# A macaron transformer block on one core: the first stage reordered over VectorE, ScalarE and GpSimd, its maxima spread over nine steps

## The chip, the core and the metric

The kernel runs on one core of one Trainium2 chip, written against its engines directly: five instruction streams (TensorE, VectorE, ScalarE, GpSimd, and SyncE, which issues most DMAs), ordered by semaphores that the program sets and waits on by hand. The metric is the time of one execution on the device, in microseconds; less is better. Before the change the median of three runs is 3564.64 us.

## The reference

The input is x of shape (4, 2048, 256), four sequences of 2048 tokens, float32. Three residual steps follow one another:

```
x = x + 0.5 * ffn(layernorm(x))
x = x + attention(layernorm(x))
x = x + 0.5 * ffn(layernorm(x))
```

The feed-forward part mixes each token with the one ahead of it in the sequence, once with mu_r and once with mu_k, then gives `sigmoid(xr @ W_r.T) * (relu(xk @ W_k.T)**2 @ W_v.T)`. Attention has 16 heads of 16 dimensions, Q, K and V with biases, rotary position products on Q and K (`q * cos + rotate_half(q) * sin`), a full softmax over 2048 keys, and an output projection with bias. Layernorm has no weights; eps is 1e-5.

## The kernel before

**Three stages.** Stage 1 runs over 16 chunks of 512 tokens (four per sequence) and does the first feed-forward part and, one chunk later, the layernorm, Q, K, V and rotary products of attention. Stage 2 runs over 64 heads (`n`; the sequence is `n % 4`, the head of it `n // 4`). Stage 3 is the second feed-forward part over 16 chunks. All tokens stay in SBUF (`xres`).

**One step of stage 1.** `step1` of each engine (step c) handles chunk c's feed-forward, chunk c - 1's attention part, and prepares chunk c + 2. The order on TensorE is written out in its `step1` (line 991): K product (`product_k`, line 930), transposes of chunk c + 1 (`next_transpose`, line 866), R product (`product_r`, line 873), transposes of attention's normalised chunk, Q and K products (line 963), V product (line 873) and the value product (`value`, line 873). Transposes land in `t_ps` (banks 0 and 1) and `v_ps` (6, 7), K as well as Q and K products in `k_ps` (2, 3), R and V in `r_ps` (4, 5), the value product in `v_ps`.

VectorE (line 786) does, in order: statistics of chunk c + 2 (`statistics`, lines 664 to 672), the token mix of c + 1 (`mix`, lines 694 to 704), the normalisation of c + 2 (line 678), the rotary cosine products and sums of c - 1 (`rotate`, lines 751 to 758), V plus its bias (line 768), gate product and residual sum of c (`combine`, lines 714 and 717), statistics of the sum, and its normalisation for attention. GpSimd (line 452) does variance plus eps and the power -0.5 (lines 427, 429), the rotary sine products (line 439), and the low halves (line 446). ScalarE evacuates PSUM (lines 537 to 576) and makes the high halves (line 583): Q and K are stored in DRAM as a rounded high part and the rest, the low part, so that single-pass matmuls of stage 2 keep their precision. `rotate` waits until the whole Q/K store of the chunk before has landed (`qk_st`). The steps 2 to 13 run in a hardware loop of three turns with four steps each.

**Stage 2.** Each head needs the maximum of every score row ahead of the softmax: 32 pairs of matmuls (line 902) of 128 queries by two blocks of 512 keys, each pair reduced by VectorE (`maximum`, line 727). The negated maxima are split in two on GpSimd (lines 469, 471), transposed (line 1026), copied by ScalarE (line 605) and stored by SP into two extra rows of the Q slot (line 363), so that the score product (line 1038) subtracts them. ScalarE takes the exponential (line 635) and TensorE adds the values (line 1053). A head has 16 steps of 128 keys; four units of maxima ride in each step, for the head after (`max_units`, line 55): 32 units (half) of head n + 1, then 32 of head n + 2. `shift_step` (line 80) puts the transpose of the shift three steps after the last maximum.

**Maxima ahead of the heads.** All of head 0 and half of head 1 come first: `first_maxima` weaves 26 pairs into steps 14 to 16 of stage 1, in the two banks of `t_ps`, and the other 6 pairs and 16 pairs of head 1 follow the stage (lines 824 to 828).

**Loads for a head.** `load_head` (line 347) issues nine DMAs on SP's queue: Q and K parts twice, into partitions 0 and 64, and the values (`vsl`, line 356), rows of 16 numbers (64 bytes). All nine count on one semaphore, `head_ld`, on which the first maximum of the head waits. `first_load` (line 365) does it for a sequence's first head; that of sequence 0 is issued at step 14. The slots of Q and K share SBUF with tiles of stage 1: slot 0 is its own, the others lie over tiles of the attention part.

Of the kernel before, what the change touches and what calls it, by code (L numbers as in the profile page):

```python
# [18 lines left out]

F32 = mybir.dt.float32  # L20
# [30 lines left out]
HALF_UNITS = UNITS // 2  # L51
# [3 lines left out]
def max_units(n, step):  # L55

    todo = [(1, u) for u in range(HALF_UNITS, UNITS)] + [(2, u) for u in range(HALF_UNITS)]
# [18 lines left out]
EARLY_STEP = CHUNKS - 2  # L76
EARLY_PAIRS = 8 + 10 + 8


def shift_step(n):  # L80

    return max_done(n) + 3
# [29 lines left out]
def macaron(nc, x, wqkv_t, bqk, bv2, wp_t, pb, wr_t, wk_t, wv_t, mu, cos, sin, ident, out):  # L112
# [8 lines left out]
    with ctx:  # L121
# [17 lines left out]
        eps = sb("eps", [P, CT])  # L139
# [6 lines left out]
        xn = sb("xn", [P, CT, DIM])  # L146
        xnT = sb("xnT", [P, 2, KO, 1 + CHUNK])
        xk = sb("xk", [P, 2, KO, CHUNK])
        xr_even = sb("xr_even", [P, KO, CHUNK])
# [15 lines left out]
        q_slot, k_slot = [sb("q_slot0", [P, SEQ])], [sb("k_slot0", [P, SEQ])]  # L165
# [3 lines left out]
        xn2 = sb("xn2", [P, CT, DIM], F32, early)  # L169
        x2T = sb("x2T", [P, KO, CHUNK], F32, early)  # L170
# [5 lines left out]
        high = sb("high", [P, 4, CHUNK], F32, early)  # L176
        vout = sb("vout", [P, CT, DIM], F32, early)
# [3 lines left out]
        for b in range(1, BATCH):  # L181
# [17 lines left out]
        class Ffn:  # L199
            def __init__(self, n):  # L200
# [3 lines left out]
                self.rstd = sem(f"rstd{n}")  # L204
                self.xn = sem(f"xn{n}")
# [23 lines left out]
        bn_a, stats_a, veps_a, rstd_a, xn_a = (sem(n) for n in ("bn_a", "stats_a", "veps_a", "rstd_a", "xn_a"))  # L229
# [10 lines left out]
        qk_st, v_st = sem("qk_st"), sem("v_st")  # L240
        QK_ST, V_ST = 2 * PARTS * 16, 16


        LOADS = 9
        ONES_LD, SHIFT_LD = 2 * 16, 2 * 16
        head_ld = [sem(f"head_ld{b}") for b in range(BATCH)]
        pad_s = sem("pad_s")
# [34 lines left out]
        def at(i, j):  # L282

            return BCHUNKS * i + j, i + j // BCHUNKS, j % BCHUNKS

        def ffn_steps(eng, step, tail):

            step(0, 0)
            step(0, 1)
            with eng.Fori(0, CHUNKS // BCHUNKS - 1) as i:  # L290
                for j in range(2, 2 + BCHUNKS):
                    step(i, j)
            for j in range(2, 4 + tail):
                step(CHUNKS // BCHUNKS - 1, j)

        def inner(i, j):

            return not isinstance(i, int)

        def has(i, j, d):  # L300
            return inner(i, j) or 0 <= BCHUNKS * i + j + d < CHUNKS

        def carries_maxima(i, j):
            return not inner(i, j) and BCHUNKS * i + j >= EARLY_STEP

# [13 lines left out]
        def _(sp):  # L319
# [13 lines left out]
            def store_v(i, j):  # L333
                c, b, q = at(i, j)
                sp.wait_ge(vout_s, 2 * c + 2)
                sp.dma_start(v_chunks[:, bass.ds(CT * c, CT), :], vout[:, :, :]).then_inc(v_st, 16)

            def store_qk(i, j):
                c, b, q = at(i, j)
                sp.wait_ge(high_s, c + 1)  # L340
                sp.wait_ge(low_s, c + 1)
                for a in range(2):
                    for part, of in ((0, high[:, 2 * a:2 * a + 2, :]), (1, rot[:, a, :, :])):
                        sp.dma_start(qk_scr[b, a, part, :, :, q * CHUNK:(q + 1) * CHUNK].rearrange("r p n -> p r n"),
                                     of).then_inc(qk_st, 16)

            def load_head(h, b):
# [3 lines left out]
                for half in (0, TILE):  # L351
# [4 lines left out]
                sp.dma_start(vsl[:, b, :, 0:HD],  # L356
                             v_scr[b * SEQ:(b + 1) * SEQ, bass.ds(h * HD, HD)].rearrange("(k p) d -> p k d", p=P)
                             ).then_inc(head_ld[b], 16)
# [820 lines left out]
```

## Time and profile before

| | us |
|---|---|
| median of 3 runs (3559.85 to 3567.16) | 3564.64 |
| the profiled execution's own time | 3538.91 |
| its span | 3537.1 |
| TensorE busy | 3387.7 (96%) |
| VectorE busy | 3005.0 (85%) |
| ScalarE busy | 2415.6 (68%) |
| GpSimd busy | 596.9 (17%) |
| mean granted TensorE clock | 0.977 |

The profile is of one execution. PE is TensorE (PEld its weight loads), DVE VectorE, ACT ScalarE, POOL GpSimd, SP SyncE (SPq its DMA issues); L717 is line 717 of the kernel. The granted clock is a share of full speed. An instruction that waits for a port or for memory counts as busy, so a long one may be a delayed one. In a timeline row, what stands in brackets is the idle time of the engine ahead of the row, and what ended it.

### The profile page before, as it was taken

The page shows a single profiled execution, that of the slowest core. Times are in us where ns is not written, and L with a number is a line of the kernel's source. Part 1 is how long each engine was busy: PE and PEld are TensorE (multiplying, and loading weights), DVE is VectorE, ACT ScalarE, POOL GpSimd, SP SyncE. Part 2 cuts the span into 40 slices and gives each one's busy share as a digit, 9 for nine tenths or more (in the row PEclk, how much of TensorE's full clock was granted, in tenths as well). Part 3 has the DMA queues.
Part 4 walks back from the last instruction along what each step waited for, and adds up shares of the span by engine and source line. Part 5 has one row for each costly group of instructions (what it writes and reads, how often), then busy time and mean ns, then how long its engine had stood idle before and what let it go on. Part 6 is the DMA issues. An engine that isn't in the chain of part 4 may idle for free.

```text
span 3537.1 us, 50813 instructions
## 1 busy us (share of the span) xinstructions
PE 3387.7 (96%) x19008; PEld 1491.6 (42%) x19008; DVE 3005.0 (85%) x3296; ACT 2415.6 (68%) x4657; POOL 596.9 (17%) x570
## 2 busy tenths in 40 slices
PE   7888677999999999999999999999999999999899
PEld 5555432333333333333333333333333333333377
DVE  7888677888888888888888888888888888888387
ACT  3333214777777777777777777777777777777733
POOL 3454430111111111111111111111111111111110
PEclk9999887999999999999999999999999999999999
DMA  5222212111111111111111111111111111110011
GB/s 181 88 87 88 104 62 90 40 41 42 42 43 42 43 40 43 41 41 42 41 42 40 40 40 41 40 40 40 40 40 40 40 40 41 42 42 18 1 45 51
DMA packets 196001, 177.42 MB, mean 50 GB/s; under 512 B 136512, under 2 KB 166464, under 8 KB 183232
## 3 DMA queue, kind: packets, MB, share of 16 engines
q1 hardware_dynamic: 194672, 173.56, 15.6%
q8 instruction: 142, 2.33, 0.3%
q10 hardware_dynamic: 1104, 0.85, 0.1%
q14 instruction: 83, 0.68, 0.1%
HBM read 121.84 MB, written 50.33 MB: 49 GB/s over the span
## 4 chain that ended last, share of the span: by engine, by line
PE 90%; DVE 6%; issue 1%; DMA 1%; POOL 1%; ACT 1%; SPq 0%; DVEq 0%; POOLq 0%; ACTq 0%
PE ps L1038 32%; PE ps L1053 29%; PE ps L902 15%; PE ps L873 5%; PE ps L963 3%; PE ps L1066 2%; PE ps L930 2%; DVE xres L717 2%; PE ps L866 1%; DMA vsl<-v_scr 1%; DVE mx L727 1%; PE ps L1060 1%; DVE gate L714 1%; DVE rot L758 0%; DVE bn L666 0%
## 5 line engine op out<-in xcount | busy, mean ns | idle before, releaser
L727 DVE TENSOR_REDUCE mx<-ps 128x1 f32<-128x1024 f32 x2048 | 2408.9, 1217 | 361.4 <-PE ps L902 359.0
L635 ACT ACTIVATE probs<-ps 128x512 f32<-128x512 f32 x4096 | 2114.6, 603 | 497.1 <-PE ps L1038 491.6
L1038 PE MATMUL ps<-q_slot,k_slot 50*128 50x512 f32 x4096 | 1506.8, 449 | 9.5 <-ACT probs L635 9.1
L902 PE MATMUL ps<-k_slot,q_slot 48*128 48x512 f32 x4096 | 1242.9, 449 | 56.6 <-DMA vsl<-v_scr 29.6
L1038 PEld LDWEIGHTS ps<-q_slot,k_slot 50*128 50x128 f32 x4096 | 680.3, 185 | 1227.0 <-ACT probs L635 1110.8
L1053 PE MATMUL ps<-probs,vsl 128*32 128x512 f32 x8192 | 1091.9, 605 | 0.7 <-ACT probs L635 0.7
L902 PEld LDWEIGHTS ps<-k_slot,q_slot 48*128 48x128 f32 x4096 | 516.5, 186 | 135.9 <-DVE mx L727 61.1
L477 POOL TENSOR_TENSOR rowsum<-oT,minus_one 128x16 f32<-128x16 f32 x64 | 186.5, 2914 | 1340.9 <-DVE oT L822 1340.9
L1053 PEld LDWEIGHTS ps<-probs,vsl 128*32 128x32 f32 x8192 | 161.2, 108 | 251.0 <-ACT probs L635 170.6
L494 POOL TENSOR_TENSOR xres<-y_sb,xres 128x256 f32<-128x256 f32 x64 | 47.2, 737 | 767.4 <-ACT y_sb L615 767.4
L963 PE MATMUL ps<-x2T,w_qkv 128*128 128x512 f32 x256 | 141.6, 703 | 0.7 <-ACT x2T L568 0.7
L866 PE MATMUL ps<-idf,xn 128*128 128x128 f32 x384 | 63.9, 321 | 69.2 <-DVE xn L678 69.2
L575 ACT ACTIVATE qkpre<-ps,b_qk 128x512 f32<-128x512 f32 x64 | 44.0, 687 | 120.7 <-PE ps L963 120.6
L439 POOL TENSOR_TENSOR prod<-qkpre,sin_t 128x512 f32<-128x512 f32 x64 | 104.8, 1659 | 109.2 <-ACT qkpre L575 109.2
L930 PE MATMUL ps<-xk,w_k 128*128 128x512 f32 x256 | 117.5, 602 | 5.1 <-DVE xr_even L702 5.1
L545 ACT ACTIVATE relu<-ps 128x512 f32<-128x512 f32 x64 | 38.1, 596 | 121.5 <-PE ps L930 121.5
L873 PE MATMUL ps<-w_v,kact 128*128 128x256 f32 x512 | 116.6, 380 | 0.5 <-ACT y_sb L615 0.5
L873 PEld LDWEIGHTS ps<-w_v,kact 128*128 128x128 f32 x512 | 96.9, 190 | 14.8 <-issue 1.0
L583 ACT ACTIVATE high<-rot 128x2048 fp32r<-128x2048 f32 x16 | 30.6, 1911 | 105.7 <-DVE rot L758 105.7
L717 DVE SCALAR_TENSOR_TENSOR xres<-gate,xres 128x512 f32 (+1 forms) x64 | 97.5, 1523 | 5.2 <-DVE gate L714 3.9
L866 PEld LDWEIGHTS ps<-idf,xn 128*128 128x128 f32 x384 | 54.2, 167 | 91.5 <-DVE xn L678 65.9
L751 DVE TENSOR_TENSOR rot<-qkpre,cos_t 128x512 f32<-128x512 f32 x64 | 76.3, 1233 | 17.7 <-ACT qkpre L575 17.2
(57 smaller groups left out, 1515.1 us busy)
## 6 DMA issues: line engine op xcount, KB each, us to landing
q_slot<-qk_scr SPq DMA_DIRECT2D x128, 256.0 KB
k_slot<-qk_scr SPq DMA_DIRECT2D x128, 256.0 KB
qk_scr<-high SPq DMA_DIRECT2D x32, 512.0 KB, 4.2
qk_scr<-rot SPq DMA_DIRECT2D x32, 512.0 KB, 4.9
q_slot<-qk_scr SPq DMA_DIRECT2D x128, 128.0 KB
k_slot<-qk_scr SPq DMA_DIRECT2D x128, 128.0 KB
v_scr<-vout SPq DMA_DIRECT2D x16, 512.0 KB, 2.9
vsl<-v_scr SPq DMA_DIRECT2D x64, 128.0 KB
```

What stands on the lines that cost most here:

```text
L439: last = nc.gpsimd.tensor_tensor(prod[:, a, half, :], qkpre[:, a, 1 - half, :], sin_t[:, span], ALU.mult)
L477: nc.gpsimd.tensor_tensor(rowsum[:, :], oT[:, :, HD], minus_one[:, :], ALU.pow).then_inc(rs_s, 1)
L635: nc.scalar.activation(probs[:, s % 2, j, :], bank(("score", n, s, j)), ACT.Exp, scale=SCALE).then_inc(exps, 1)
L717: nc.vector.scalar_tensor_tensor(out=xs, in0=g, scalar=0.25, in1=xs, op0=ALU.mult, op1=ALU.add).then_inc(f.out, 1)
L727: nc.vector.tensor_reduce(mx[:, b % 2, pair // 2, pair % 2:pair % 2 + 1], m_ps[:, k:k + 2, :].rearrange("p a n -> p (a n)"), AX.X, ALU.max ...
L866: last = nc.tensor.transpose(to[:, ko, t * P:(t + 1) * P], src[:, t, ko * P:(ko + 1) * P], idf[:, :])
L873: last = nc.tensor.matmul(to[:, t // 2, (t % 2) * DIM:(t % 2 + 1) * DIM], lhsT[:, ko, t * P:(t + 1) * P], w[:, ko, cols], start=ko == 0, s ...
L902: return nc.tensor.matmul(m_ps[:, kc % 2 if early else kc, :], q_slot[b][rows, qb * P:(qb + 1) * P].bitcast(F32R), k_slot[b][rows, kc * 51 ...
L930: last = nc.tensor.matmul(k_ps[:, mo, :], w_k[:, ko, mo * P:(mo + 1) * P], xk[:, par, ko, :], start=ko == 0, stop=ko == KO - 1)
L963: last = nc.tensor.matmul(k_ps[:, u % 2, :], w_qkv[:, ko, u * P:(u + 1) * P], x2T[:, ko, :], start=ko == 0, stop=ko == KO - 1)
L1038: nc.tensor.matmul(bank(("score", n, s, j)), k_slot[b][rows, s * P:(s + 1) * P].bitcast(F32R), q_slot[b][rows, j * 512:(j + 1) * 512].bitc ...
L1053: last = nc.tensor.matmul(o_ps[VCOLS * j:VCOLS * (j + 1), :], vsl[:, n % BATCH, s, :], probs[:, s % 2, j, :], start=s == 0, stop=s == KB - 1)
```

## The change

- **Maxima**: EARLY_STEP is 8 in place of 14. Steps 8 to 15 carry four pairs each (head 0 whole), step 16 and the end of the stage ten pairs of head 1. In the heads the split of units is 44 of head n + 1 and 20 of head n + 2, and the shift comes two steps after the last maximum. The next chunk's transposes wait for the maxima that share their banks.
- **Normalisation** moves from VectorE to ScalarE in stage 1 (four instructions per chunk with a scale and a bias per partition). VectorE adds eps and negates the mean; GpSimd does the power and one small product. Low halves move from GpSimd to VectorE, one step later, and their store gets a semaphore apart from that of the high halves; `rotate` waits for the low store.
- **Cosine products** take Q and K from PSUM, with the bias as a scalar; Q/K banks are free when these have read them (`rcos` for `qev`). ScalarE still evacuates for the sine products.
- **V** is copied by ScalarE without its bias; GpSimd adds the bias to the loaded values of each head (`bias_values`), and the first value product of a head waits for it.
- **Value loads** leave `load_head`: head 0's in four parts at steps 8 to 11, the others one per head on SP's queue after the store of the shift, for head n + 2.
- `first_load` of sequence 0 is issued at step 7, that of sequence 1 at step 15 (slot 1 now lies over `xk`, `xr_even` and `xn`), that of sequence 2 after the last low store, that of sequence 3 in head 0. Steps are unrolled; the hardware loops of stages 1 and 3 are gone.

```
-HALF_UNITS = UNITS // 2
+AHEAD_UNITS = 20
-EARLY_STEP = CHUNKS - 2
-EARLY_PAIRS = 8 + 10 + 8
+EARLY_STEP = CHUNKS // 2
+EARLY_PAIRS = PAIRS + AHEAD_UNITS // 2
-    return max_done(n) + 3
+    return max_done(n) + 2
```

On SP:

```
+            def load_values(n, part, parts):
+                b, h, blocks_ = n % BATCH, n // BATCH, KB // parts
+                k0 = part * blocks_
+                rows = slice(b * SEQ + k0 * P, b * SEQ + (k0 + blocks_) * P)
+                sp.dma_start(vsl[:, b, k0:k0 + blocks_, 0:HD],
+                             v_scr[rows, h * HD:(h + 1) * HD].rearrange("(k p) d -> p k d", p=P)
+                             ).then_inc(v_ld[b], 16)
...
+            def step1(c):
+                if c >= 2:
+                    store_low(c - 2)
+                if c == EARLY_STEP - 1:
+                    sp.wait_ge(pad_s, 3)
+                    first_load(0)
+                if EARLY_STEP <= c < EARLY_STEP + 4:
+                    load_values(0, c - EARLY_STEP, 4)
+                if c == CHUNKS - 1:
+                    sp.wait_ge(f1.rps, 2 * CHUNKS)
+                    first_load(1)
                 if c == CHUNKS:
                     store_shift(0, 0)
+                if c >= 1:
+                    store_v(c - 1)
+                    store_high(c - 1)
+            ffn_steps(step1, 1)
+            store_low(CHUNKS - 1)
+            first_load(2)
+            load_values(1, 0, 1)
...
                 if n + 1 < HEADCOUNT:
                     store_shift(n + 1, (b + 1) % BATCH)
+                if n == 0:
+                    first_load(3)
+                if n + 2 < HEADCOUNT:
+                    load_values(n + 2, 0, 1)
```

On GpSimd:

```
+            def bias_values(n):
+                b, h = n % BATCH, n // BATCH
+                pool.wait_ge(v_ld[b], 16 * (h + (4 if b == 0 else 1)))
+                v = vsl[:, b, :, 0:HD]
+                nc.gpsimd.tensor_tensor(v, v, b_v[:, 0:1, h * HD:(h + 1) * HD].to_broadcast([P, KB, HD]),
+                                        ALU.add).then_inc(v_biased, 1)
```

On ScalarE:

```
+            def step1(c):
+                if has(c):
+                    relu_k(f1, c)
+                if has(c + 1):
+                    evacuate_T(f1, c + 1)
+                if c == CHUNKS:
+                    copy_shift(0, t_ps[:, 0, :])
+                if has(c - 1):
+                    normalise(c - 1, 1, xn2, nmr_a, tps_a, xn_a)
+                if has(c):
+                    ffn_r(f1, c, 0)
+                if has(c - 1):
+                    evacuate_x2T(c - 1)
+                if has(c):
+                    ffn_r(f1, c, 1)
...
+                if has(c - 1):
+                    evacuate_qk(c - 1, 0)
+                if has(c):
+                    square_k(f1, c)
+                if has(c - 1):
+                    evacuate_qk(c - 1, 1)
+                if has(c + 2):
+                    normalise(c + 2, 0, xn, f1.nmr, f1.tps, f1.xn)
+                if has(c - 1):
+                    high_halves(c - 1, 0)
+                    evacuate_v(c - 1)
+                    high_halves(c - 1, 1)
```

On VectorE:

```
+            def rotate(c):
+                q = c % BCHUNKS
+                span = slice(q * CHUNK, (q + 1) * CHUNK)
+                if c:
+                    dve.wait_ge(lo_st, HALF_ST * c)
...
+                for a in range(2):
+                    for half in range(2):
+                        u = 2 * a + half
+                        dve.wait_ge(qev, 4 * c + u + 1)
+                        nc.vector.scalar_tensor_tensor(out=rot[:, a, half, :], in0=k_ps[:, half, :], scalar=b_qk[:, u:u + 1],
+                                                       in1=cos_t[:, span], op0=ALU.add, op1=ALU.mult).then_inc(rcos, 1)
+                    early_maximum(c + 1, 1)
+                for a in range(2):
+                    dve.wait_ge(rcos, 4 * c + 2 + 2 * a)
+                    dve.wait_ge(prod_s, 2 * c + 1 + a)
+                    nc.vector.tensor_tensor(rot[:, a, 0, :], rot[:, a, 0, :], prod[:, a, 0, :], ALU.subtract)
+                    nc.vector.tensor_tensor(rot[:, a, 1, :], rot[:, a, 1, :], prod[:, a, 1, :], ALU.add).then_inc(rot_s, 1)
+                early_maximum(c + 1, 1)
...
+            def step1(c):
...
+                    statistics(c + 2, 0, f1.bn, f1.stats, f1.veps, f1.nmr)
+                early_maximum(c, 2 if c == CHUNKS else 0)
+                if has(c - 2):
+                    low_halves(c - 2)
+                if has(c + 1):
+                    mix(f1, c + 1)
+                if c == CHUNKS:
+                    early_maximum(c, 2)
+                if has(c - 1):
+                    rotate(c - 1)
+                if has(c):
+                    combine(f1, c)
+                    dve.wait_ge(f1.out, 2 * c + 2)
+                    statistics(c, 1, bn_a, stats_a, veps_a, nmr_a)
+                    early_maximum(c, 1)
```

On TensorE:

```
+            def next_transpose(f, c):
                 pe.wait_ge(f.xnT, 2 * c)
+                if f is f1 and c > EARLY_STEP + 1:
+                    pe.wait_ge(mxd, 4 * (c - 1 - EARLY_STEP))
                 transpose_chunk(t_ps, xn, f.xn, f.tps, c)
...
+                if has(c - 1):
+                    transpose_x2(c - 1)
...
+                    project_qk(c - 1, 0)
+                    early_max(c, 1)
+                    project_qk(c - 1, 1)
+                    early_max(c, 1)
+                    project_v(c - 1)
+                if has(c):
+                    value(f1, c, True)
+                early_max(c, 1)
```

Inside `value` another `early_max(c, 1)` stands after the first half of the product.

## Rows read from the trace of the kernel before

**Rows 1.** Windows by stage: time, busy us of each engine, granted clock, DMA share, GB/s.

```profile
62.11:415.00 352.89, 299.42 (x1044) 194.82 (x1045) 296.17 (x552) 120.77 (x177) 177.36 (x108) 0.90 0.24 89
578.25:3350.00 2771.75, 2762.15 (x16719) 1080.42 (x16718) 2407.93 (x2160) 2177.61 (x4282) 341.25 (x382) 1.00 0.13 39
```

**Rows 2.** Chain that ended last, first stage: start us, us, what.

```profile
57.79 4.32 DVE xres L717
...
384.31 4.32 DVE xres L717
```

**Rows 3.** Timeline of TensorE in one turn (start, us), the last at full clock.

```profile
235.87 1.04 PE L866 MATMUL ps<-idf,xn 128*128 128x128 f32 x8
...
244.99 1.97 PE L866 MATMUL ps<-idf,xn 128*128 128x128 f32 x8 [4.63 <-DVE xn L678]
246.79 8.75 PE L963 MATMUL ps<-x2T,w_qkv 128*128 128x512 f32 x16
...
258.83 3.62 PE L873 MATMUL ps<-w_v,kact 128*128 128x256 f32 x16
262.29 3.60 PE L930 MATMUL ps<-xk,w_k 128*128 128x512 f32 x8
...
399.46 3.70 PE L963 MATMUL ps<-x2T,w_qkv 128*128 128x512 f32 x8
```

**Rows 4.** Windows of 4 us: the one that begins with those transposes.

```profile
244.98:249.00 4.02, 4.01 (x11) 2.74 (x12) 3.82 (x13) 1.19 (x2) 2.11 (x2) 0.50 0.33 125
```

**Rows 5.** Timeline of VectorE and GpSimd in the same turn.

```profile
234.70 4.94 POOL L446 TENSOR_TENSOR rot<-rot,high 128x2048 fp32r<-128x2048 f32 x1 [4.57 <-ACT high L583]
235.16 0.68 DVE L714 SCALAR_TENSOR_TENSOR gate<-gate,ps 128x512 f32<-128x512 f32 x1
236.00 4.20 DVE L717 SCALAR_TENSOR_TENSOR xres<-gate,xres 128x512 f32 x1 [0.15 <-DVE gate L714]
...
241.77 0.28 DVE L671 BATCH_NORM_AGGREGATE mv<-bn 128x2 f32<-128x6 f32 x3
...
247.03 1.92 POOL L429 TENSOR_TENSOR rstd<-veps,minus_half 128x4 f32<-128x4 f32 x1
```

**Rows 6.** Groups by line and form, 60 to 400 us: busy us, mean ns, idle before.

```profile
L575 ACT ACTIVATE qkpre<-ps,b_qk 128x512 f32<-128x512 f32 x46 | 31.6, 687 | 68.5 <-PE ps L963 68.5
...
L756 DVE TENSOR_TENSOR rot<-rot,prod 128x1024 f32<-128x1024 f32 x11 | 13.5, 1225 | 13.5 <-POOL prod L439 13.5
...
L697 DVE SCALAR_TENSOR_TENSOR xk<-xr_odd,mus,xnT 128x512 f32<-128x512 f32 x12 | 8.5, 749 | 0.2
```

**Rows 7.** DMA issues, 60 to 420 us: KB each, median us from issue to landing.

```profile
qk_scr<-rot SPq DMA_DIRECT2D x26, 512.0 KB, 4.6
```

**Rows 8.** Timeline, end of the first stage: SP and TensorE.

```profile
427.39 19.41 SPq L373 DMA_DIRECT2D k_slot<-ones  x2
...
486.20 0.50 PE L902 MATMUL ps<-k_slot,q_slot 48*128 48x512 f32 x2 [0.27 <-DVE mx L727]
...
557.33 1.22 PE L902 MATMUL ps<-k_slot,q_slot 48*128 48x512 f32 x4 [10.94 <-DMA vsl<-v_scr]
```

**Rows 9.** Timeline, end of the first stage: last sum, last maxima, first value product.

```profile
508.77 0.69 DVE L717 SCALAR_TENSOR_TENSOR xres<-gate,xres 128x512 f32<-128x512 f32 x1
...
558.16 18.19 DVE L727 TENSOR_REDUCE mx<-ps 128x1 f32<-128x1024 f32 x16 [12.79 <-PE ps L902]
...
578.25 1.93 PE L1053 MATMUL ps<-probs,vsl 128*32 128x512 f32 x8
```

**Rows 10.** Timeline of one head; last row: DMA GB/s, 1183 to 1227 in 40 slices.

```profile
1206.59 0.22 POOL L471 TENSOR_TENSOR shift<-negmax,shift 128x16 fp32r<-128x16 f32 x1
...
1210.72 0.28 PE L1026 MATMUL ps<-idf,shift 128*32 128x128 f32 x1
...
1211.33 1.34 SPq L363 DMA_DIRECT2D q_slot<-shiftT  x2
...
GB/s 0 15 67 82 89 112 119 134 89 104 104 97 105 59 60 45 60 52 52 52 61 25 12 0 0 0 2 27 0 0 0 0 0 0 0 0 0 0 0 0
```

More of the change, by code:

```diff
@@ L18 @@
 from contextlib import ExitStack
+from itertools import cycle
 F32 = mybir.dt.float32
@@ L279, in macaron, with ffn_steps, has, next_of @@
         W_LD_1, W_LD, W_LD_A = 16 * len(FIRST_LOADS), 16 * len(FFN_LOADS), 16 * len(ATTN_LOADS)
[L282 to L304, printed above, removed]
+        def ffn_steps(step, tail):
+            for c in range(CHUNKS + tail):
+                step(c)
+        def has(c):
+            return 0 <= c < CHUNKS
+        def next_of(numbers, count):
+            return [next(numbers) for _ in range(count)]
+        def carries_maxima(c):
+            return EARLY_STEP <= c <= CHUNKS
         def head_steps(step):
@@ L562, in qk_evacuate, with ffn_r, normalise @@
-            def qk_evacuate(i, j):
-                c, b, q = at(i, j)
+            def ffn_r(f, c, m):
+                act.wait_ge(f.rps, 2 * c + 1 + m)
+                if c:
+                    act.wait_ge(f.out, 2 * c - 1 + m)
+                nc.scalar.activation(gate[:, 2 * m:2 * m + 2, :].rearrange("p a d -> p (a d)"), r_ps[:, m, :],
+                                     ACT.Tanh, scale=0.5).then_inc(f.gate, 1)
+            def normalise(c, w, to, s_nmr, s_free, s_xn):
+                act.wait_ge(s_nmr, c + 1)
+                if c:
+                    act.wait_ge(s_free, 2 * c)
+                for t in range(CT):
+                    last = nc.scalar.activation(to[:, t, :], xres[:, CT * c + t, :], ACT.Identity,
+                                                scale=rstd[:, w, t:t + 1], bias=nmr[:, w, t:t + 1])
+                last.then_inc(s_xn, 1)
@@ new lines, in low_halves, with open_ffn @@
+            def low_halves(c):
+                dve.wait_ge(high_s, 2 * c + 2)
+                whole = rot[:, :, :, :].rearrange("p a f n -> p (a f) n")
+                nc.vector.tensor_tensor(whole.bitcast(F32R), whole, high[:, :, :], ALU.subtract).then_inc(low_s, 1)
+            def open_ffn(f, landed):
+                for c in range(2):
+                    if landed:
+                        dve.wait_ge(landed[c], 16)
+                    statistics(c, 0, f.bn, f.stats, f.veps, f.nmr if landed else None)
+                    if c:
+                        if landed:
+                            dve.wait_ge(w_ld_1, W_LD_1)
+                        mix(f, 0)
+                        dve.wait_ge(f.tps, KO)
+                    normalise(c, 0, xn, f.rstd, f.xn)
```

601 lines of the change are left out of this document (254 added, 347 removed).

## The prediction

> **What bounds the kernel now.** I read the windows by stage first [rows 1]. In the 64 heads TensorE is busy 2762.15 of 2771.75 us at granted clock 1.00, and nothing here shortens its work; in the first stage it has 299.42 of 352.89 us at clock 0.90, VectorE 296.17. So the change can pay only before 578.25 us, where the first value product of the heads starts [rows 9].
>
> The chain of waits turns once per chunk there [rows 2]: eleven turns between the two rows, 326.5 us, 29.68 us each. The timeline of one turn says what closes it [rows 3]. TensorE ends the value product at 262.45 and needs only K, a transpose and R (8.3 us) before it wants the normalised chunk for attention; in the turn shown it waits 4.63 us for it. Then its transposes take 1.97 us where the others take 1.04, because the clock came back at 0.50 for 4.02 us [rows 4].
>
> VectorE is what comes late. Its last residual sum takes 4.20 us, because GpSimd's low half (4.94 us from 234.70) is running; the same engine's gate product, which has one operand in PSUM, took 0.68 us under that same instruction [rows 5]. An uncovered sum of this line takes 0.69 us [rows 9].
>
> At the end of the stage, two loads of values stop the maxima. SP's next issue is stuck 19.41 us, TensorE waits 10.94 us for values that the maxima do not read, and 16 maxima then run one by one for 18.19 us, 1.14 us each [rows 8, 9]. From the end of chunk 15's sum (508.77 + 0.69 = 509.46) to the first value product pass 68.8 us.
>
> **A turn without maxima (chunks 2 to 7).** TensorE's work at full clock, from rows at clock 1.00: K 3.60, transposes 1.04, R 3.62, transposes 1.04, Q and K 7.40 (two times eight instructions of 3.70), V 3.62, value 3.62, together 23.94 us [rows 3].
> - Attention's normalised chunk. From the end of the value product: two gate products and sums, of which the second pair counts, 0.68 + 0.69 + 0.2 of waits = 1.6 us; statistics 1.85 (240.20 to 242.05) [rows 5], plus two tiny new operations (bounds 0.1 to 0.6; I take 0.3); GpSimd's root, which takes 1.9 us when it meets VectorE and about half of that otherwise, and the small product of mean and root, together 1.4; then four ScalarE instructions of 128x256. The trace has no ScalarE instruction with a scale and a bias per partition from SBUF. Nothing at all is the end below; above, the 128x512 with a bias at 0.69 us each [rows 6]; I take 0.4, as half the elements lie nearer to a half than to a whole. Sum 6.8 us, 7.9 at the upper price. TensorE has K, transposes and R for 8.26 us, so the wait of 4.63 goes, and with it the half clock.
> - ScalarE copies the transposed chunk before the first Q product: 0.3 us not covered, as now.
> - The cosine products read PSUM, so that the second pair of Q/K products waits for VectorE in place of ScalarE. In front of it VectorE now does statistics (2.15), the low half (two times the 1.23 us of 128x1024, 2.45) [rows 6], and the mix; and the rotation waits until that low half has been stored, 4.6 us from issue to landing [rows 7], 4.9 with the issue. That is 1.6 + 2.15 + 2.15 + 2.45 + 4.9 = 13.25 us after the value product. The mix is done no later: 8.35 + 1.23 + four instructions of 0.75 + 0.2 = 12.8. TensorE gets to the second pair at 8.26 + 1.04 + 0.3 + 3.7 = 13.3, the first cosine product (0.68) ends at 14.0: 0.8 us of wait.
> - V's bias moves to the heads and its copy to ScalarE, which has room (120.77 us busy of 352.89) [rows 1]. Its row order puts high halves and the V copy after the last normalise; they end before the next K product.
>
> Sum 23.94 + 0.3 + 0.8 = 25.0; for hand-overs between engines that I left out 0.5: **25.5 us**. Between 24.3 (no wait) and 28.
>
> GpSimd's roots can still meet VectorE's low half. In the row, the root that began at 247.03 took 1.92 us while VectorE's work went on, so GpSimd waited [rows 5]; I price it at zero. The Trainium skill (SBUF — State Buffer, "Who interferes with whom") has whichever instruction starts first keep the shared ports to its end; with the root first, VectorE would be the one that waits. By that rule the low half waits up to 1.0 us in 14 turns, 14 us, and the total would be that much higher.
>
> **A turn with four maxima (chunks 8 to 15).** Each pair is two matmuls, 0.50 us [rows 8], and one VectorE maximum, 1.2 us with its hand-over [rows 9]. All pairs use the two banks of the transposes, so the next transpose waits for the fourth maximum, which stands behind the statistics. The loop, from the end of a residual sum: statistics 2.15, maximum 1.2, transposes 1.04, R 3.62, transposes and copy 1.34, Q and K 7.4 with two pairs 1.0 and 0.4 of cosine wait, V 3.62, half of value 1.8, third pair 0.5, its maximum 1.2 ahead of the sums, both gate products and sums 3.1: 28.4, hand-overs 0.6: **29 us**. TensorE has in it the rest of value, a pair and K (5.9 us) against VectorE's 7.65, so it idles 1.75 us ahead of each transpose.
>
> **The tail.** From the end of chunk 15's sum: statistics, last maximum of head 0 and negation 3.5; two pairs one by one 3.6; low half of chunk 14 2.45 and its store 4.9, to 14.5; transposes at half clock and first Q/K pair beside it to 18; cosines, three maxima and the second pair to 24.1; four rotation sums (2.5) and a maximum to 27.9; high half on ScalarE to 28.7; low half to 31.2; its store to 36.1; the value bias on GpSimd 1 to 2: first value product at **38 us** instead of 68.8. The value loads wait for nobody there: head 0's came in quarters from chunk 8 on.
>
> **The heads.** They start with 10 pairs of head 1 instead of 16, so three more steps late in the kernel carry maxima: zero, as TensorE's share is full either way. The shift goes one step earlier after the maxima (two instead of three). Its parts are ready at 1206.81 and transposed at 1210.72 [rows 10], 3.9 us to spare, of which a step (43.3 us per head by 16) takes 2.7: no wait, 1.2 us left. The store on SP's queue moves by two steps, 5.4 us, to 1218; the DMA engines are idle from 1208 to the end of that head at 1227 apart from it [rows 10], so it lands some 5 us before the next head's first score. Values load after it, a head and a half ahead of their use; their bias is one GpSimd instruction per head. Its cover is GpSimd's idle time, 2430 of 2772 us [rows 1]. I price all of it at zero. The third stage keeps its work; zero.
>
> **Sum.** Start: chunk 1's sum ended at 62.11; 3.5 us of port wait go, and ScalarE's square comes 1.8 us later in chunk 0: 60. Then six turns of 25.5 to 213 (240.20 before, the sum of 236.00), eight of 29 to 445 (509.46), tail 38 to 483 (578.25). Gain 2 + 25 + 37 + 31 = 95 us. The profiled execution took 3538.9 us, so 3444 in its terms; the median of the runs is 3564.64, 25.7 us above it, and there the forecast is **3470 us**. Turns of 24.3 and 27, and a tail of 34, would give 122 us; turns of 26.5 and 30.5 and a tail of 43 give 72. Its own range is 3443 to 3493.
>
> **Rivals.**
> 1. TensorE's clock falls in the idle 1.75 us of each of chunks 8 to 15. For it: after 4.63 us of idleness the clock came back at 0.50 for 4.02 us [rows 3, 4]; against it, this gap is a third of that. It costs 2.0 us of work per turn, and as much again if the third maximum and the sums slip with it: 16 to 32 us, so 3486 to 3502. The Trainium skill (TensorE: Matmul & The Clock Gate, "HAM oscillation") describes a loop whose wait lowers the clock anew in every turn; that would be this case. 0.17.
> 2. The low half's store becomes the bound. It is the one new wait of the rotation on a DMA, with two stores of 512 KB behind one another and GpSimd's sine products meeting VectorE's sums. If the second only starts when the first has landed (4.6 more), each of 14 turns is 3 to 4.5 us longer: 42 to 63 us, 3512 to 3533. Against: the 4.6 us in the row already stands behind another store. 0.11.
> 3. Slower. SP's one queue now has value loads after the shift and head loads behind them; a value load has held SP for 19.41 us [rows 8]. If head loads then run into the next shift's store, TensorE waits at each head's first score. The store has 5 us to spare, and 95 us over 62 heads is 1.5 us: from 6.5 us late on the kernel is slower. At 9 us late, 4 us by 62 heads, 248 - 95 = 153 us, 3718. Against: the bytes per head are the same, and their traffic ended 25 us into the head [rows 10]. 0.06.
> 4. The stage gets shorter, but the heads give it back once: values or slots of heads 1 to 3 come late and TensorE starts cold. 30 to 90 us, 3500 to 3560. 0.06. That nothing changes has little room: 0.02 within this.
>
> **Numbers.** The forecast has 0.60. A measurement here tells 0.2% (7 us) from no change. Faster by more: 0.60 + 0.17 + 0.11 + 0.04 = 0.92; within: 0.02; slower: 0.06. The range takes the forecast's own, the first rival and the nearest edge of the second: 3443 to 3513.
>
> **What would show it.** Right: turns of 25 to 26 us in chunks 2 to 7 with no wait ahead of the attention transposes and clock near 1.00; the residual sum at 0.69 in every turn; 28 to 30 us in chunks 8 to 15; first value product near 483 us; heads still at 43.3 us. Wrong: a wait of several us ahead of the second Q/K pair (the store), transposes of 2 us (the clock), a TensorE wait on the shift or values in every head.

## The result and the profile after

| | before | after |
|---|---|---|
| median of four runs each, us | 3565.71 (3559.85 to 3567.16) | 3426.86 (3425.79 to 3432.63) |
| profiled execution: time, span, us | 3538.91, 3537.1 | 3432.63, 3430.5 |
| end of chunk 1's sum, of chunk 7's, of chunk 15's, us | 62.11, 240.20, 509.46 | 57.02, 198.3, 422.9 |
| first value product of the heads, us | 578.25 | 464.05 |

The ratio is 0.9617, interval 0.9600 to 0.9634: faster, by 138.8 us between the medians and by 106.6 between the two profiled spans. The forecast was 3470, its range 3443 to 3513: the change gained more than that.

Windows of the kernel after (columns as in [rows 1]): chunks 2 to 7, chunks 8 to 15, the heads until 3200, and their last 40 us.

```profile
57.02:198.30 141.28, 137.50 (x529) 91.60 (x528) 119.31 (x259) 90.15 (x156) 60.44 (x48) 1.00 0.32 117
198.30:422.90 224.60, 204.58 (x757) 125.74 (x755) 178.59 (x345) 115.44 (x198) 74.18 (x60) 0.97 0.29 103
464.12:3200.00 2735.88, 2732.45 (x16568) 1071.57 (x16571) 2405.84 (x2132) 2150.05 (x4228) 381.50 (x440) 1.00 0.13 40
3200.00:3220.00 20.00, 17.37 (x94) 5.78 (x93) 5.20 (x26) 15.53 (x32) 2.75 (x3) 1.00 0.00 1
3220.00:3230.00 10.00, 9.29 (x43) 2.97 (x40) 5.41 (x10) 6.45 (x14) 0.00 (x0) 0.78 0.00 0
3230.00:3240.00 10.00, 9.48 (x33) 2.23 (x33) 0.00 (x0) 5.37 (x11) 0.00 (x0) 0.50 0.00 0
```

In chunks 2 to 7 TensorE is now busy 137.50 of 141.28 us at clock 1.00, where the first stage of before had 299.42 of 352.89 at 0.90 [rows 1]: TensorE itself is the bound. The last two rows are a surprise: the clock falls to 1.2 GHz (0.50) in the last head, where steps without maxima leave TensorE less than full (17.37 of 20 us in the row ahead of them).

One turn without maxima, the timeline of TensorE (start, us):

```profile
145.73 3.62 PE L923 MATMUL ps<-w_v,kact 128*128 128x256 f32 x16
149.18 3.60 PE L974 MATMUL ps<-xk,w_k 128*128 128x512 f32 x8
...
153.49 3.62 PE L923 MATMUL ps<-w_r,xr_even 128*128 128x256 f32 x16
156.94 1.04 PE L916 MATMUL ps<-idf,xn 128*128 128x128 f32 x8
158.32 3.67 PE L999 MATMUL ps<-x2T,w_qkv 128*128 128x512 f32 x8 [0.34 <-ACT x2T L598]
162.53 3.70 PE L999 MATMUL ps<-x2T,w_qkv 128*128 128x512 f32 x8 [0.54 <-DVE rot L812]
```

The wait of 4.63 us ahead of attention's transposes [rows 3] is gone, and they take 1.04 us. The two new waits are as small as forecast (0.3 and 0.8). Note the starts: a group "of 3.62" begins 3.45 us before the next. In the same turn VectorE and GpSimd:

```profile
150.53 0.69 DVE L775 SCALAR_TENSOR_TENSOR xres<-gate,xres 128x512 f32<-128x512 f32 x1
...
155.27 2.29 DVE L825 TENSOR_TENSOR rot<-rot,high 128x2048 fp32r<-128x2048 f32 x1
155.44 2.98 POOL L446 TENSOR_TENSOR rstd<-veps,minus_half 128x4 f32<-128x4 f32 x1 [0.72 <-DVE veps L733]
...
167.03 2.96 POOL L459 TENSOR_TENSOR prod<-qkpre,sin_t 128x512 f32<-128x512 f32 x2 [1.74 <-ACT qkpre L605]
167.66 1.20 DVE L818 TENSOR_TENSOR rot<-rot,prod 128x512 f32<-128x512 f32 x1
168.78 1.75 DVE L819 TENSOR_TENSOR rot<-rot,prod 128x512 f32<-128x512 f32 x1
```

The second sum takes 0.69 us where it took 4.20 [rows 5]. The chain that ended last goes through the low half's store in such a turn:

```profile
131.55 2.20 DVE rot L825
133.77 0.36 SPq L340
...
134.17 3.74 DMA qk_scr<-rot
...
137.93 0.76 DVE rot L812
```

A turn with maxima, TensorE: it idles 1.29 us ahead of the transposes, and those take 1.06 us.

```profile
258.17 3.70 PE L974 MATMUL ps<-xk,w_k 128*128 128x512 f32 x8
263.16 1.06 PE L916 MATMUL ps<-idf,xn 128*128 128x128 f32 x8 [1.29 <-issue]
...
285.14 3.70 PE L974 MATMUL ps<-xk,w_k 128*128 128x512 f32 x8
```

Two places are worse than forecast: chunk 8, whose turn takes 34.53 us (chunks 9 to 14 take 26.97 each), and the tail, from the end of chunk 15's sum to the first value product.

```profile
188.04 6.96 SPq L385 DMA_DIRECT2D k_slot<-ones  x2
196.25 7.35 SPq L336 DMA_DIRECT2D v_scr<-vout  x1
...
205.77 3.04 SPq L340 DMA_DIRECT2D qk_scr<-rot  x2
...
215.27 1.41 DVE L812 SCALAR_TENSOR_TENSOR rot<-ps,b_qk,cos_t 128x512 f32<-128x512 f32 x2 [6.38 <-DMA qk_scr<-rot]
...
216.08 6.60 PE L999 MATMUL ps<-x2T,w_qkv 128*128 128x512 f32 x8 [6.24 <-DVE rot L812]
...
427.68 0.79 PE L946 MATMUL ps<-k_slot,q_slot 48*128 48x512 f32 x2 [6.30 <-DMA k_slot<-qk_scr]
...
464.05 1.93 PE L1109 MATMUL ps<-probs,vsl 128*32 128x512 f32 x8
```

SP issues the eight loads of sequence 0's first head at one time and then sits in its next issues; the low half behind them is stored late, and VectorE, then TensorE, wait for that store. At 427.68 the maxima wait for head 1's K.

### The profile page after: what moved, and what is told of

The parts are those of the page before. It is cut to its first block, busy times and chain, and to the rows that moved or that the text cites. A ratio compares the mean times of both kernels' runs of the same rounds, so it can differ in the third digit from the quotient of the medians.

```text
span 3430.5 us, 50295 instructions
## 1 busy us (share of the span) xinstructions
PE 3358.9 (98%) x19008; PEld 1475.1 (43%) x19008; DVE 2928.2 (85%) x3272; ACT 2489.4 (73%) x4825; POOL 560.8 (16%) x601
## 4 chain that ended last, share of the span: by engine, by line
PE 94%; DVE 2%; DMA 1%; issue 1%; ACT 1%; SPq 1%; POOL 0%; DVEq 0%; ACTq 0%
PE ps L1092 33%; PE ps L1109 30%; PE ps L946 15%; PE ps L923 7%; PE ps L999 3%; PE ps L974 3%; PE ps L1122 2%; PE ps L916 1%; DMA qk_scr<-rot 1%; PE ps L1116 1%; DMA k_slot<-qk_scr 1%; DVE rot L825 1%; DVE bn L721 0%; PE ps L1061 0%; ACT probs L688 0%
## 5 line engine op out<-in xcount | busy, mean ns | idle before, releaser
L946 PEld LDWEIGHTS ps<-k_slot,q_slot 48*128 48x128 f32 x4096 | 514.7, 185 | 91.2 <-DVE mx L783 31.2
L481 POOL CAST shift<-negmax 128x16 fp32r<-128x16 f32 x64 | 12.6, 197 | 806.1 <-DVE negmax L790 806.0
L999 PE MATMUL ps<-x2T,w_qkv 128*128 128x512 f32 x256 | 123.2, 626 | 12.7 <-DVE rot L812 8.0
L446 POOL TENSOR_TENSOR rstd<-veps,minus_half 128x4 f32<-128x4 f32 x48 | 73.1, 1522 | 300.0 <-DVE veps L733 300.0
L812 DVE SCALAR_TENSOR_TENSOR rot<-ps,b_qk,cos_t 128x512 f32<-128x512 f32 x64 | 48.0, 751 | 68.3 <-ACT qkpre L605 61.7
L459 POOL TENSOR_TENSOR prod<-qkpre,sin_t 128x512 f32<-128x512 f32 x64 | 83.1, 1320 | 126.4 <-ACT qkpre L605 126.4
L721 DVE BATCH_NORM_STATS2 bn<-xres 128x6 f32<-128x256 f32 x192 | 67.2, 412 | 27.7 <-issue 27.0
L999 PEld LDWEIGHTS ps<-x2T,w_qkv 128*128 128x128 f32 x256 | 48.1, 198 | 73.3 <-issue 51.3
```

The lines of the kernel that those rows point to most:

```text
L446: nc.gpsimd.tensor_tensor(rstd[:, w, :], veps[:, w, :], minus_half[:, :], ALU.pow).then_inc(s_rstd, 1)
L459: last = nc.gpsimd.tensor_tensor(prod[:, a, half, :], qkpre[:, a, 1 - half, :], sin_t[:, span], ALU.mult)
L946: return nc.tensor.matmul(m_ps[:, kc % 2 if PAIRS * n + u // 2 < EARLY_PAIRS else kc, :], q_slot[n % BATCH][rows, qb * P:(qb + 1) * P].bit ...
L999: last = nc.tensor.matmul(k_ps[:, u % 2, :], w_qkv[:, ko, u * P:(u + 1) * P], x2T[:, ko, :], start=ko == 0, stop=ko == KO - 1)
```

## The experiments

**Where the time between profile and median lies.** The forecast carried over 25.7 us by which the median of before lay above its profiled execution. Two matmuls per pair of maxima that is missing in the last 20 (after) or 23 (before) steps, into idle banks and read by nobody, keep TensorE busy there: b_busy and a_busy. In b_unroll the loops of the kernel before are written out.

```diff
+ if not units: fill(n, s)   # at both places of a pair
+   nc.tensor.matmul(m_ps[:, k, :], q_slot[...], k_slot[...], start=True, stop=True)   # k in (2, 3)
```

> The kernel before, with TensorE kept at work where no maxima ride: in the last 23 steps of the heads it issues four matmuls per step on data of the current head into two free PSUM banks, and nobody reads them. Why is the median before 25.7 us above the profiled execution? Theory A (the clock falls in the steps without maxima, in most executions): the median drops by 20 to 30 us to some 3538, the profile stays at 3537 +- 3. Theory B (the hardware loops of stage 1 cost more where nothing is profiled): the median stays at 3565 +- 5. Theory C (the executions simply differ all over): it stays as well.

> The kernel before with the loops of stages 1 and 3 written out as single steps, nothing else changed. Theory B: the median drops by 20 to 30 us. Theories A and C: within 5 us of the kernel before in the median, and turns of 29.7 us in the profile as before.

> The kernel after, with the same four matmuls in the last 20 steps of the heads. Theory A: 0 to 10 us faster than the kernel after (3426.9), so 3417 to 3427, and no window at granted clock 0.50 in the last two heads. Theories B and C: no change from 3427 within 3 us, or the extra matmuls cost up to 3 us.

Measured: b_busy 3541.02 (3539.92 to 3543.77, 10 runs) beside 3548.5 (3538.64 to 3567.36, 19 runs) of the kernel before; ratio 0.9972 (0.9952 to 0.9992). b_unroll 3550.79 (3539.43 to 3566.14). a_busy 3425.15 (3424.15 to 3426.15). Windows of a long execution of b_unroll, span 3564.5, which has the kernel before's instructions without its loops:

```profile
3280.00:3300.00 20.00, 17.93 (x102) 6.05 (x99) 7.25 (x7) 15.60 (x32) 1.16 (x3) 1.00 0.01 2
3300.00:3320.00 20.00, 17.86 (x73) 4.97 (x73) 0.72 (x1) 12.64 (x25) 4.22 (x3) 0.70 0.00 1
3320.00:3340.00 20.00, 19.19 (x59) 5.81 (x63) 1.42 (x6) 10.18 (x21) 0.73 (x1) 0.50 0.00 0
```

The timeline of TensorE in b_unroll shows the moment:

```profile
3302.61 0.50 PE L1034 MATMUL ps<-q_slot,k_slot 50*128 50x512 f32 x1 [0.45 <-ACT probs L631]
3303.04 1.07 PE L1049 MATMUL ps<-probs,vsl 128*32 128x512 f32 x8
...
3307.83 0.55 PE L1034 MATMUL ps<-q_slot,k_slot 50*128 50x512 f32 x1 [0.45 <-ACT probs L631]
3308.31 1.93 PE L1049 MATMUL ps<-probs,vsl 128*32 128x512 f32 x8
```

A step without maxima takes 2.6 us, and TensorE waits 0.45 us of it for ScalarE's exponentials; at 3308.31 the same eight matmuls take 1.93 instead of 1.07 us, with no longer wait ahead of them. In the profiled execution of before the clock stood at 1.00 to 3350 [rows 1], and its span was 3537.1. The heads begin at nearly the same time in both (first value product at 578.25 and 579.0) and end at 3351.4 and 3377.9, so 25.8 of the 27.4 us between the spans arise in the heads, and the clock in the last steps is what differs there. It falls in some executions and not in others. With the filler, more work gives less time and hardly any spread, and the clock stays:

```profile
3220.00:3240.00 20.00, 19.78 (x111) 7.61 (x104) 8.00 (x22) 12.41 (x25) 2.81 (x1) 1.00 0.00 1
```

(that is a_busy). Between the kernels with filler the change gains 3541.0 - 3425.2 = 115.8 us. Of the 138.8 between medians, 24.7 (3565.7 - 3541.0) are put down to what before lost to the clock in those four runs, less 1.7 that after lost. How much a median loses is a matter of the draw: among the 19 runs beside b_busy the median of before was only 7.5 us above the filled kernel, so of theory A the cause holds and the 20 to 30 us do not.

Why after loses less was the next question. It has 21 steps without maxima where before has 24, by its plan of maxima. a_again is the changed kernel unaltered; b_ahead and a_behind exchange the plans.

```diff
- HALF_UNITS = UNITS // 2      # b_ahead, on the kernel before
+ HALF_UNITS = 20
- AHEAD_UNITS = 20             # a_behind, on the changed kernel; six more pairs ahead of the heads
+ AHEAD_UNITS = UNITS // 2
```

> The changed kernel again, unaltered, for the spread of its executions. Theory S (three steps fewer without maxima, so less time in which the clock falls): all executions from 3424 to 3433 us. Theory L (the first four executions were lucky, the same chance as before the change): some executions up to 3445 to 3452, a spread of 20 us or more.

> The kernel before with only the plan of maxima in the heads changed as in the change: the heads begin with 10 pairs of head 1 done instead of 16, and 21 steps without maxima stand at the end instead of 24. Six maxima of 1.14 us fewer ahead of the first head: 6.8 us. Theory S: executions from 3531 to 3540 us, a spread of at most 9. Theory L: from 3531 to 3560, a spread of 20 us or more, as the kernel before.

> The changed kernel with the old plan: 16 pairs of head 1 ahead of the heads (six more, one by one after the first stage) and 24 steps without maxima at the end. Theory S: executions from 3431 to 3460 us, a spread of 20 us or more, as the kernel before. Theory L: the same spread as a_again.

Measured: a_again 3425.43 (3423.42 to 3443.73, 6 runs), b_ahead 3546.15 (3541.13 to 3568.65, 12), a_behind 3452.51 (3437.69 to 3459.12, 6). Executions more than 8 us above the fastest of their kernel: with 24 steps 47 of 62 for before (one of 9772.12 us, far outside the others, left out), 7 of 10 for b_unroll and 4 of 6 for a_behind; with 21 steps 3 of 10 for after and 4 of 12 for b_ahead. Neither theory holds as it was put: the spread stays at 20 to 30 us, so the clock can still fall, but long executions are about a third instead of three quarters. The samples of the variants are small. The fastest execution of b_ahead is no faster than before's (3541.13, 3538.64) although its heads begin 6 us earlier, at 572.05; its only wait of TensorE from 600 to 3150 us shows one reason:

```profile
PE ps L1053 <- DMA k_slot<-ones: 6.3, 1, 6.3
```

SP sat 20.05 us in the issue of a first head's rows of ones (from 594.53), and TensorE stood ahead of a value product until 616; the granted clock was 0.84 from 607 to 615 and 0.78 from 615 to 640. The changed kernel, which loads heads 2 and 3 later, has no such wait.

**The parts of the change, one by one**, all on a_busy except the last, on b_busy. First GpSimd's low half, put back (a_lowpool), then alone (b_lowdve):

```diff
- nc.vector.tensor_tensor(whole.bitcast(F32R), whole, high[:, :, :], ALU.subtract)   # a_lowpool; b_lowdve the reverse
+ nc.gpsimd.tensor_tensor(whole.bitcast(F32R), whole, high[:, :, :], ALU.subtract)
```

> The kernel a_busy (the changed kernel with TensorE kept at work in the last steps), with the low halves back on GpSimd behind the sine products, as before the change. Theory P (GpSimd's long two-operand instruction blocks VectorE's residual sum, which closes the turn): the second residual sum takes 3 to 4.5 us again in chunks 2 to 7 instead of 0.69, the root comes behind it, and turns there rise from 23.5 to 26.5 to 29 us; total 30 to 60 us above 3425. Rival Q (the gain came from taking normalisation and the V bias off VectorE, and the port does not matter): turns stay within 1 us of 23.5, since VectorE loses 2.3 us of work per turn; total 3415 to 3435.

> The kernel before with the matmuls that keep TensorE busy in the last heads, and of the change only one part: the low half on VectorE, behind the normalisation that ends its turn, instead of on GpSimd. Theory P (GpSimd's low half on top of the residual sum is the largest single loss of the turn): the second sum falls from 4.2 to 0.7 us while 2.3 us are added to VectorE behind it, so turns of 26 to 28 us instead of 28.9 to 30.3, first value product 530 to 565 instead of 578, time 3490 to 3528 against 3541. Rival Q (the other moves are needed first, since VectorE is as full as before): within 10 us of 3541, or slower.

Measured: a_lowpool 3495.81 (3494.37 to 3496.27), 70.7 us over a_busy: theory P, and more than its 30 to 60, since turns 9 to 15 rise too, from 27.0 to between 31.2 and 33.6 us. The sum meets the low half again, here in the timeline of both engines, and turns 2 to 7 are 28.0 to 29.4 us.

```profile
171.69 4.53 POOL L465 TENSOR_TENSOR rot<-rot,high 128x2048 fp32r<-128x2048 f32 x1 [3.63 <-ACT high L626]
...
172.04 4.73 DVE L781 SCALAR_TENSOR_TENSOR xres<-gate,xres 128x512 f32<-128x512 f32 x1
```

b_lowdve 3525.32 (3524.17 to 3526.16), 15.7 under b_busy: the sum is 0.69 and the turns are 27 us; the last two, with the maxima, take 61.7 and 38.5, more than before's 57.7 and 34.2. So the time is at the weak edge of what theory P expected. There VectorE, with its other work still on it, is late for attention's transposes as it was, by less:

```profile
172.06 1.11 PE L867 MATMUL ps<-idf,xn 128*128 128x128 f32 x8 [2.27 <-DVE xn L671]
```

Both normalisations back on VectorE (a_normdve), and the cosine products back to SBUF operands (a_cosin):

```diff
- act: normalise(c - 1, 1, xn2, ...); normalise(c + 2, 0, xn, ...)     # a_normdve
+ dve: the same, after mix(f1, c + 1) and after attention's statistics
- nc.vector.scalar_tensor_tensor(out=rot[:, a, half, :], in0=k_ps[:, half, :], ...)   # a_cosin
+ nc.vector.tensor_tensor(rot[:, a, half, :], qkpre[:, a, half, :], cos_t[:, span], ALU.mult)
- pe.wait_ge(rcos, ...)
+ pe.wait_ge(qev, ...)
```

> The changed kernel with those matmuls, and both normalisations back on VectorE at the places that they had before, as four instructions of 0.41 us each, so eight more per turn on VectorE and eight fewer on ScalarE; GpSimd still makes the root alone. VectorE is busy 19.75 us of a turn of 23.45. Theory N (the move to ScalarE carries part of the gain): 3.3 us more work and a wait for the root in each turn, so VectorE becomes the bound, turns 2 to 7 of 25 to 27.5 us, turns 9 to 15 of 28 to 30, first value product 485 to 515, time 3447 to 3478. Rival C (VectorE has room, the low halves alone did it): turns within 0.5 us, time at most 3433.

> The changed kernel with those matmuls, and the cosine products made from ScalarE's copy of Q and K in SBUF, as before the change, so that TensorE's next Q/K product waits for that copy and not for VectorE. Theory M (an operation of VectorE on two operands in SBUF meets GpSimd's sine products): the cosine products take 1.2 us instead of 0.75, 1.8 us more per turn, and with turns 2 to 7 bound by TensorE most of it shows in turns 9 to 15: 3430 to 3445. Rival F (TensorE is freed earlier, since it no longer waits for VectorE): turns the same or up to 0.5 us shorter, 3418 to 3427.

Measured: a_normdve 3500.11 (3498.73 to 3502.09), 75.0 us over a_busy and more than theory N expected: turns 2 to 14 take 30.8 to 32.5 us. In its timeline VectorE's normalisations take 1.38 us for four in one place and 2.31 in another, everything behind them is later, TensorE waits 5.99 us ahead of the second Q/K pair, and that pair takes 5.37 instead of 3.70 us, at a granted clock of 0.69:

```profile
156.91 1.38 DVE L734 TENSOR_SCALAR xn<-xres,mv,rstd 128x256 f32<-128x256 f32 x4 [1.19 <-POOL rstd L446]
...
167.67 2.31 DVE L734 TENSOR_SCALAR xn<-xres,mv,rstd 128x256 f32<-128x256 f32 x4
...
170.70 5.37 PE L1001 MATMUL ps<-x2T,w_qkv 128*128 128x512 f32 x8 [5.99 <-DVE rot L808]
```

a_cosin 3421.43 (3420.61 to 3421.98), 3.7 us under a_busy: rival F. A cosine product from SBUF took 0.779 us on the mean, not 1.2. GpSimd's sine products do meet it, but start behind it: in one turn three cosine products start at 161.55, 163.27 and 164.99 and take 0.69 us each, and the sine product beside each starts 0.05 to 0.06 us later and takes 1.76 us, where the first two of a turn of after, beside cosine products from PSUM, take 1.25 each. TensorE's second pair no longer waits for VectorE: turns of 22.99 instead of 23.46. In this kernel that part of the change costs time.

Maxima not spread (a_nospread: the 42 early pairs after the stage), and the value loads put back into the heads' loads (a_vsl):

```diff
- return EARLY_STEP <= c <= CHUNKS     # a_nospread
+ return c > CHUNKS
- load_values(...)                     # a_vsl, LOADS = 9
+ sp.dma_start(vsl[:, b, :, 0:HD], ...).then_inc(head_ld[b], 16)   # at the end of load_head
```

> The kernel a_busy with no maxima inside the turns: the 42 early pairs follow the stage, one by one in the two banks of the transposes. Turns 8 to 15 should fall from 27.0 to 23.5 us, which gives 28 us back; 42 pairs by 1.14 us cost 48. Theory R (spreading in itself is worth little, the load waits were): total 3435 to 3450, so 10 to 25 us above 3425. Rival S (spreading is the main part of the gain of the second half): 50 us or more above.

> The kernel a_busy with the values back in the head loads: nine DMAs count on the semaphore on which the first maximum of a head waits, and the separate value loads are gone. Theory V (a value load holds SP and the first maxima for some 19 us): TensorE waits 10 to 20 us for it in step 8 and again at the first pair of head 1, the heads stay at 43.3 us each; total 20 to 45 us above 3425. Rival W (hidden behind the turns by now): within 5 us.

Measured: a_nospread 3483.59 (3483.42 to 3484.28), 58.4 over a_busy: rival S. Its turns 9 to 13 take 23.5 us, so four maxima cost a turn 3.5 us; but behind the stage a pair takes 2.20 us from start to start, not the 1.14 of the expectation, with TensorE at the lower clock (0.50 from 430 to 500), and the tail is 121.6 us.

```profile
451.09 0.79 PE L938 MATMUL ps<-k_slot,q_slot 48*128 48x512 f32 x2 [1.41 <-DVE mx L780]
453.29 0.79 PE L938 MATMUL ps<-k_slot,q_slot 48*128 48x512 f32 x2 [1.41 <-DVE mx L780]
```

a_vsl 3433.15 (3429.92 to 3434.77), 8.0 over a_busy, 4.3 of them ahead of the first value product: between the two theories. TensorE waits 7.77 us in step 8 and 6.81 at head 1's first pair, where it waits 6.63 and 7.05 in a_busy too. The undone parts add up to 70.7 + 75.0 + 58.4 + 8.0 - 3.7 = 208 us, far over the 115.8 of the whole: each of the large ones alone puts VectorE's work back ahead of TensorE's. They are needed together, and b_lowdve's 15.7 shows the same from the other side. Not undone alone were V's copy on ScalarE with its bias on GpSimd, the earlier first loads and the earlier shift; what each of them is worth is not shown.

**Chunk 8.** K of sequence 0's first head loaded a step earlier than its Q: for both sequences in a_split, for sequence 0 alone in a_best; a_final adds a_cosin's edit.

```diff
- if c == EARLY_STEP - 1: first_load(0)
+ if c == EARLY_STEP - 2: first_load(0, ("k",))
+ if c == EARLY_STEP - 1: first_load(0, ("q",))
```

> The kernel a_busy with the first head's load cut in two: K's four DMAs of sequence 0 in step 6, Q's in step 7; for sequence 1, K's at the end of step 14, Q's in step 15 as soon as the K product is done. Theory L (in step 7 the eight loads fill SP's queue, the V and high stores and then the low store of the next step come some 9 us late, and TensorE waits 6.24 us for the cosine products; at the first pair of head 1 it waits 6.30 us for the slot): both waits go or fall below 2 us, total 8 to 15 us below 3425. Rival M (the transfers, not the issue, are late, and come no earlier): within 4 us.

> The changed kernel with the matmuls that keep TensorE busy in the last heads, and of the split loads only the first: K of sequence 0 is loaded in step 6 and Q in step 7, while sequence 1 is loaded whole at the end of the stage as in the change. Theory H (only the jam of eight loads and four stores at chunk 8 is taken away): chunk 8's turn falls from 34.5 to 25 to 27 us, chunk 15's stays at 28.2, the first value product comes 7 to 10 us before 462.8, and the kernel takes 3415 to 3418 us against 3425.2 without the split. Rival L (what the split of sequence 1 cost comes from the split itself, wherever it stands): 3420 or more.

> The two edits that helped, together: the changed kernel with the matmuls that keep TensorE busy in the last heads, K and Q of sequence 0's first head loaded in steps 6 and 7, and the cosine products from ScalarE's copy in SBUF. If they add up: 3425.2 - 7.8 - 3.8 = 3413.6, so 3412 to 3415.5; the first value product near 451 to 453 us. If the shorter turns only make TensorE wait for something else (the low half's store, as the rotation already waits for it in turns 2 to 7): 3416 to 3419, no faster than with the split alone.

Measured: a_split 3420.42 (3419.45 to 3422.12), 4.7 under a_busy and not the 8 to 15 of theory L: chunk 8's turn is 25.35 us, but chunk 15's is 32.13, where sequence 1's loads now come earlier, and a low half's store takes 9.86 us on the chain:

```profile
391.43 9.86 DMA qk_scr<-rot
```

a_best 3417.37 (3416.04 to 3418.26), theory H: chunk 8 at 25.34, chunk 15 at 27.0. a_final 3414.16 (3413.14 to 3416.25, ratio to before 0.9594, 0.9576 to 0.9611): the two gains add up to within 0.6 us. It is the fastest version here, 12.7 us under the changed kernel's median.

## Why the prediction was wrong

| term | forecast | profiled execution |
|---|---|---|
| end of chunk 1's sum | 60 | 57.0 |
| turns 2 to 7 | 6 x 25.5 = 153 | 141.3 |
| turns 8 to 15 | 8 x 29 = 232 | 224.6 |
| tail | 38 | 41.1 |
| heads, third stage, more than before | 0 | 6.7, 0.9 |
| profiled execution | 3444 | 3432.6 |
| median above it | 25.7 | -5.8 |

**The step that failed** is "25.7 us above it, and there the forecast is 3470". It took the distance between one execution and the median for a constant of the kernel. The runs showed what it was: the clock in the last 24 steps without maxima, which had not fallen in the profiled execution; the four timed runs of before were all long ones (3559.85 to 3567.16), and b_busy, which keeps the clock up, has 3541.0. In after's runs it was the other way round: the clock had fallen in the profiled one (6.7 us in the heads) and hardly in the other three. That is 31.5 of the 43 us by which the forecast missed. Which executions were drawn is chance; that such a distance is carried over as a constant is the error. The gain that the change itself makes, 115.8 us, lies within the 72 to 122 that the terms were given, near its upper end and 21 over the 95 that were forecast. "Heads at zero" holds in time with the filler on both (2958.7 us from the first value product to the end for b_busy, 2959.2 for a_busy), but not without it: the plan with three steps more of maxima was priced at zero "as TensorE's share is full either way", and long executions are rarer with it (b_ahead, a_behind).

**The turns were priced too long.** TensorE's 23.94 us were added from durations, and those overlap the next group by some 0.17 us each (3.62 long and 3.46 from start to start, from 258.83 to 262.29 in [rows 3]; it could be read there). Eight groups make 1.4 us, and the 0.5 for hand-overs was not needed: 23.45 to 23.8 instead of 25.5, and below the 24.3 that was given as the end without any wait. The same overlap, and 1.29 us idle ahead of the transposes instead of 1.75, make 26.97 of 29. The start came 3.0 us earlier than forecast as well: chunk 0's sum ended at 33.87 instead of 33.42, but chunk 1's turn fell from 28.69 to 23.15. The waits themselves were right: 0.34 and 0.54 us where 0.3 and 0.8 stood (by the forecast's own 14.0 and 13.3 the second is 0.7). ScalarE's four normalising instructions take 2.08 us, 0.59 for one and 0.50 from one to the next, between the bounds 0 and 0.69 and over the 0.4 taken; the time is covered by TensorE's other work.

**Chunk 8 and the tail were priced too short.** That eight head loads, issued ahead of a low half's store, delay it was not in the sum: 7.6 us over its neighbours (34.53 - 26.97) and 9.2 over a_best, which takes the loads apart and has 25.34. Neither was the wait of 6.30 us for head 1's K in the tail; a_split, which loads it earlier, has a tail of 39.4 but loses 5.2 us in chunk 15 (32.13 instead of 26.97).

**GpSimd's root at nothing** held: it took 2.98 us, but VectorE's low half beside it 2.29. By the Trainium skill (SBUF — State Buffer, "Who interferes with whom") the one that issues first goes on; the trace agrees, since the low half starts 0.17 us before the root. The other order is there too: a sine product starts 0.63 us before the first of the rotation's sums, and two of these take 1.20 and 1.75 us instead of 0.68, 1.6 us that the forecast did not have; where TensorE is the bound no wait of it follows.

**The rivals.** 1: the idle time is there (1.29 us), the clock did not fall by it; the transposes behind it take 1.06 us up to chunk 14. In chunk 15 TensorE waits 2.15 us for ScalarE's normalised chunk, and attention's transposes take 1.55. 2: the low half's store is on the chain, but lands in 3.74 us and costs TensorE 0.5; only in chunk 8 did it become the bound. 3 and 4: no wait to speak of in the heads up to 3200 (TensorE busy 2732.45 of 2735.88 us); b_ahead shows what rival 4 would look like.

## What to carry to other kernels

Before a forecast is moved from a profiled execution to a median, find out what lies between them; where executions of one kernel spread by 30 us, look at the granted clock of the stretches in which TensorE is less than full, and fill them. Add the starts of groups, not their durations, when an engine is the bound. Parts that relieve the same engine need not have gains that add: here undoing any one of the three large parts cost half of the whole or more, and making one of them alone gave 15.7 of 115.8 us.

## What the runs showed of the hardware that was not expected

TensorE's clock fell to 1.2 GHz in steps where it waited 0.45 us in every 2.6, in most executions of one kernel (some three of four by their times) and not in the others; matmuls that nobody reads kept it at 2.4 GHz and made the kernel faster (3541.0 beside 3548.5). The Trainium skill (TensorE: Matmul & The Clock Gate, "A second HAM failure mode: psum-queue depth-cycling") describes a kernel whose brief idle times between groups of matmuls make the clock go back and forth; the traces here agree: the clock fell in steps with such short waits, was back for one value product of 1.06 us (at 3357.22 in b_unroll) and fell again. They add that one execution falls and the next does not.

In b_unroll the granted clock stayed at 0.50 from 3320 to 3340, where TensorE was busy 19.19 of 20 us. Why one execution falls and the next does not is not settled.
